# Softmax attention in paired strips, with its first steps placed behind the last gated layers, in a one-core audio tower

## The chip, the cores and the metric

The kernel runs on one core of a Trainium2 chip. The metric is device time in microseconds, of one launch that computes everything from inputs in memory to the output in memory. Engines are TensorE (PE, with its weight loads PEld), VectorE (DVE), ScalarE (ACT), GpSimd (POOL) and SyncE (SP), each with an in-order queue of its own; they meet through semaphores. All data is fp32.

## The reference

Eight sequences of 375 frames go through five stages. Cut to what matters (`T` = 371 frames after the first convolution, width 128, 8 heads of 16):

```
h = relu(conv5(x))                                    # (8, 371, 128)
h = h + gated_attention(layernorm(h))                 # "gated layers"
# the part that the change is about:
x1 = layernorm(h)
q, k, v = x1 @ Wq + bq, x1 @ Wk + bk, x1 @ Wv + bv    # 8 heads of 16
attn = softmax(q k^T / sqrt(16))                      # 371 x 371 per head and sequence
t = layernorm(x1 + (attn v) @ Wo + bo) * g + b
idx, gw = argmax / max of softmax(t @ gate_W + gate_b)
h = h + gw * expert_idx(t)                            # 8 experts, gelu
h = h + linear_attention_4_layers(layernorm(h))
h = h + top2_of_8_experts(layernorm(h))
```

The softmax is the ordinary one: exponentials, divided by their sum over the keys.

## The kernel before, in words

**Gated layers.** Work is laid out feature by time: 128 partitions are features, the free axis is time. Four sequences at a time have a lane; a lane is a set of buffers in `big` of width `W1` and two PSUM banks, `bank1(l, 0..1)` = banks 2l and 2l + 1. `in_pairs` (line 350) runs a generator `stage` on each engine for four pairs of lanes: pair i starts 13 steps after pair i - 1 and has 25 parts, one a step (64 steps in all), so two pairs are under way most of the time, and in the last 13 steps only the last pair (sequences 6 and 7, lanes 2 and 3, banks 4 to 7) is. Its parts on PE in those steps are: swaps, turns of keys and of u and v, similarity, k times v, two chunks of the gated product, centring, variance, and the output projection. Each engine issues the same step order; what a part needs it waits for by semaphore. DVE ends a pair with convolution taps and `h_done`.

**Softmax, sequence by sequence.** Behind `in_pairs`, each engine waits for `h_done` of all sequences and for `pads2` (POOL's clearing of padding, line 569 on), does a little setup (`kq_bias`, the fold of `wo`), and then walks the same list, `softmax_parts` (line 259). An entry such as `("exp", n, u, h)` means for PE its scores and for ACT its exponential. The list is a hand-written software pipeline: while sequence n has its exponentials, n + 1 has its maxima and n + 2 its norm, keys and queries, n - 1 its output projection and second norm, n - 2 its gating.

There are 8 heads: four strips r of 32 rows, each with an even and an odd head. Per sequence there are six groups u of two halves h.
- `max`: scores with queries in the output partitions, four matmuls with 32 rows and 371 columns, one for each strip, into banks 0 to 3. DVE reduces all four banks in one instruction (line 1601). The negated maxima go through a transpose (`shift`) into a spare row of the queries, so that the key scores come out already shifted.
- `exp`: key scores, keys in the output partitions. A half h covers strips 2h and 2h + 1, two key tiles of 186 columns each, into banks 4 and 5 (both halves the same two banks). ACT takes the exponential of both banks in one instruction (line 1288).
- `pv`: value product, four matmuls with 32 output columns for each key tile x, bank 6 (line 865). The denominators are matmuls of the exponentials with ones into the other half of bank 6 (line 874). For four of the six groups POOL first adds the two key tiles (line 606), so one denominator tile is enough; for the other two PE does both tiles.
- `heads`: reciprocal by Ln and Exp on ACT, product on DVE. All else (`mean`, `var`, `keys`, `queries`, `wo`, `var5`, `values`, `turn`) is full 128-row matmuls in bank 7.

An fp32 matmul shows in the trace as two matmul instructions and two weight loads. Most matmuls have line 668, that of the helper `project`; the tile shape tells them apart. A row of the timeline merges adjacent matmuls of one line and shows the first one's shape: in the loop, `x16` with 371 columns is a maximum of all four strips and a key half behind it.

**Behind softmax.** DVE routes tokens to experts in two halves; the first runs beside sequences 5 to 7. In the last sequence POOL's loop puts three row sends (line 580) ahead of each of its four additions. The experts' weights (`ffn`, 3 blocks) are sent for by SP once `h_done` is complete and are used some 300 us later.

Of the kernel before, what the change touches and what calls it, by code (L numbers as in the profile page):

```python
# [149 lines left out]
def audio_tower(nc, cst_d, xcol_d, gat_d, smx_d, w1_d, b1_d, w2_d, b2_d, lay_d, gate1_d, wa_d, wb_d, wc_d, out_d):  # L150
# [4 lines left out]
    GROUPS = 6  # L155

# [3 lines left out]
    FREE = FW + 3 * E * FCH * P  # L160
    with ExitStack() as ctx:
# [38 lines left out]
        ffn = [big[:, FW + i * EF:FW + (i + 1) * EF].rearrange("p (e f) -> p e f", e=E) for i in range(3)]  # L200
# [22 lines left out]
        for name, w in (("x1", 4 * TP), ("q", 3 * 2 * TP), ("k", 3 * 2 * TP), ("vz", 2 * TILES * HEADS * ROW),  # L223
                        ("xc", TP), ("sq4", TP), ("rstd4", TP), ("o", TP), ("rec", HQ), ("r", TP), ("sq5", TP),
# [3 lines left out]
        assert c2.n <= BIG  # L228
# [29 lines left out]

        def softmax_parts():

            for n in range(-2, SEQ + 2):
                yield from there_only(
                    ("exp", n, 0, 0), ("pv", n - 1, 5, 0), ("turn", n - 2), ("max", n + 1, 1), ("exp", n, 0, 1),
                    ("pv", n - 1, 5, 1), ("mean", n + 2),
                    ("exp", n, 1, 0), ("heads", n - 1, 1), ("max", n + 1, 2), ("exp", n, 1, 1), ("pv", n, 0, 0),
                    ("var", n + 2), ("pv", n, 0, 1),
                    ("exp", n, 2, 0), ("wo", n - 1), ("pv", n, 1, 0), ("x1", n + 2), ("max", n + 1, 3), ("exp", n, 2, 1),
                    ("pv", n, 1, 1), ("square", n - 1),
                    ("exp", n, 3, 0), ("keys", n + 2), ("pv", n, 2, 0), ("max", n + 1, 4), ("exp", n, 3, 1),
                    ("pv", n, 2, 1), ("queries", n + 2),  # L270
                    ("exp", n, 4, 0), ("heads", n, 0), ("var5", n - 1), ("max", n + 1, 5), ("exp", n, 4, 1),
                    ("pv", n, 3, 0), ("values", n + 1), ("pv", n, 3, 1),
                    ("shift", n + 1), ("exp", n, 5, 0), ("norm5", n - 1), ("pv", n, 4, 0), ("exp", n, 5, 1),
                    ("max", n + 2, 0), ("pv", n, 4, 1))
                if n == 5:
                    yield "place", 0

        def there_only(*parts):
            return [p for p in parts if 0 <= p[1] < SEQ]
# [27 lines left out]
        assert cf.n <= BIG  # L307
# [9 lines left out]
        cr0 = route_columns(c2.n, TT // 2, B0)  # L317
        cr1 = route_columns(FREE + L4 * c4.n, TT, B1)
        assert cr0.n <= BIG and cr1.n <= BIG
# [30 lines left out]
        def in_pairs(program):  # L350
            pairs = [program(g, pair) for g in range(G1) for pair in ((0, 1), (2, 3))]
            for t in range(BEHIND * (len(pairs) - 1) + PARTS):
# [183 lines left out]
        def _(pool):  # L536
# [30 lines left out]
            pool.wait_ge(sem("h_done"), L1 + SEQ)  # L567
# [27 lines left out]
            for n in range(SEQ):  # L595
                for i, u in enumerate((0, 1, 3, 4)):
                    if n == SEQ - 1:
                        pool.wait_ge(sem("slots"), 1)
                        for j in range(3 * i, 3 * i + 3):
                            send_row(N0, j, j)  # L600
# [7 lines left out]
            pool.wait_ge(sem("slots"), 2)  # L608
            pool.wait_ge(sem("rows_sent"), 16 * TT // 2)
            for j in range(TT // 2, TT):  # L610
                send_row(N0, j, j)
# [51 lines left out]
        def _(pe):  # L663
# [18 lines left out]


# [116 lines left out]
            in_pairs(stage)  # L800
# [3 lines left out]
            pe.wait_ge(sem("pads2"), 1)  # L804
            pe.wait_ge(sem("smx_loaded"), 48)

# [5 lines left out]
            def place(bank, choices, tiles):  # L812


                pe.wait_ge(sem("choices"), choices)
                w = E * (tiles.stop - tiles.start)
# [1280 lines left out]
```

## Time and profile before

| | |
|---|---|
| median of 3 runs | 1468.11 us (1465.28 to 1470.11) |
| profiled execution, its own time | 1470.46 us |
| span of that execution | 1468.7 us |
| mean granted TensorE clock | 0.909 |
| busy: PE, PEld | 1241.1, 780.7 us |
| busy: DVE, ACT, POOL | 793.4, 611.8, 300.9 us |

The span runs from the first to the last instruction of one profiled execution. Busy time is the union of an engine's instructions; matmuls overlap in the array, so a mean duration times a count is more than busy time. In a timeline row the bracket is the idle time of the engine before it, and what ended it.

### The profile page before, as it was taken

The numbers are of one execution on the slowest core, as the hardware profiler recorded it, in microseconds if no ns is written. First come the engines' busy times: TensorE is split into PE (matmuls) and PEld (weight loads), VectorE is DVE, ScalarE is ACT, GpSimd is POOL, SyncE is SP. The second block draws the span as 40 slices with busy tenths as digits, with TensorE's granted clock in tenths as the row PEclk, the third lists the DMA queues.
The fourth block names the chain that finished last, engine by engine and source line by source line (L and its number), as shares of the span: only waits on it lengthen the run. The fifth ranks groups of instructions, "written<-read, shape, count | busy, mean of one in ns | idle before, by whom it ended". The sixth has DMA issues, their size and how long they took to land.

```text
span 1468.7 us, 32027 instructions
## 1 busy us (share of the span) xinstructions
PE 1241.1 (85%) x12548; PEld 780.7 (53%) x12549; DVE 793.4 (54%) x1579; ACT 611.8 (42%) x1072; POOL 300.9 (20%) x333
## 2 busy tenths in 40 slices
PE   5788796769999999699778998878899877999992
PEld 3455464425555555377445555555555544666661
DVE  2686967444555561344456566566766554333335
ACT  3554454313454443244245454544544442333330
POOL 1211202001121124303322121111223405004106
PEclk9899998957999997699779999989999998999995
DMA  7000000040000000122140000000000002112112
GB/s 256 17 0 1 0 1 0 0 186 1 2 1 2 1 1 23 43 58 64 42 175 2 19 18 5 16 17 2 18 14 29 24 6 64 46 36 73 55 36 86
DMA packets 38056, 53.01 MB, mean 36 GB/s; under 512 B 4369, under 2 KB 32017, under 8 KB 36529
## 3 DMA queue, kind: packets, MB, share of 16 engines
q1 hardware_dynamic: 33328, 41.85, 8.4%
q0 software_dynamic: 4608, 9.45, 2.2%
q8 instruction: 91, 1.49, 0.4%
q14 instruction: 29, 0.23, 0.0%
HBM read 34.01 MB, written 17.27 MB: 35 GB/s over the span
## 4 chain that ended last, share of the span: by engine, by line
PE 68%; DVE 16%; ACT 7%; issue 5%; POOL 3%; DMA 1%; DVEq 0%; SPq 0%; POOLq 0%; ACTq 0%
PE ps L668 36%; PE ps L1000 6%; PE ps L990 3%; PE ps L1168 3%; PE ps L1047 3%; PE ps L865 3%; DVE big L1997 2%; POOL big L590 2%; PE ps L1165 2%; PE ps L769 1%; PE ps L766 1%; ACT big L1288 1%; PE ps L752 1%; PE ps L780 1%; DVE big L2018 1%
## 5 line engine op out<-in xcount | busy, mean ns | idle before, releaser
L668 PE MATMUL ps<-big 16*64 16x64 f32 (+6 forms) x4608 | 349.2, 313 | 31.0 <-ACT big L1288 7.2
L668 PEld LDWEIGHTS ps<-big 16*64 16x64 f32 (+4 forms) x4608 | 182.9, 155 | 139.5 <-issue 95.0
L668 PE MATMUL ps<-big,cst 128*128 128x376 f32 (+3 forms) x400 | 164.2, 537 | 64.0 <-ACT big L1217 20.1
L668 PEld LDWEIGHTS ps<-big,cst 128*128 128x128 f32 x400 | 75.1, 210 | 125.2 <-issue 44.3
L1288 ACT ACTIVATE big<-ps 128x744 f32<-128x744 f32 (+1 forms) x96 | 75.9, 790 | 119.2 <-PE ps L668 119.2
L590 POOL DMA_INDIRECT big<-slot_y,slot_no x72 | 68.1, 945 | 256.9 <-DMA slot_y<-big 236.1
L1000 PE MATMUL ps<-big 128*128 x832 | 110.6, 276 | 2.3 <-DVE big L1807 1.0
L1997 DVE TENSOR_TENSOR big<-ps,cst 128x768 f32<-128x768 f32 x64 | 58.3, 953 | 97.7 <-PE ps L668 97.7
L668 PE MATMUL ps<-big,lay 128*128 128x376 f32 x256 | 99.5, 525 | 13.5 <-DVE big L2018 7.9
L1000 PEld LDWEIGHTS ps<-big 128*128 128x128 f32 x832 | 101.2, 192 | 3.6 <-issue 3.6
L1601 DVE TENSOR_REDUCE big<-ps 128x4 f32<-128x1484 f32 (+1 forms) x48 | 81.8, 1703 | 35.8 <-PE ps L668 35.6
L631 POOL TENSOR_TENSOR big<-big 128x376 f32<-128x376 f32 x32 | 26.5, 827 | 335.5 <-DVE big L1969 335.5
L606 POOL TENSOR_TENSOR big<-big 128x744 f32<-128x744 f32 x32 | 48.0, 1500 | 220.5 <-ACT big L1288 220.5
L580 POOL DMA_INDIRECT slot_x<-big,slot_no x72 | 69.6, 967 | 94.5 <-DVE tile_expert L1753 74.4
L1355 ACT ACTIVATE big<-ps 128x512 f32<-128x512 f32 x104 | 61.3, 590 | 53.2 <-PE ps L990 53.2
L1796 DVE COPY big<-ps 128x128 f32<-128x128 f32 x102 | 29.3, 287 | 92.6 <-PE ps L968 92.6
L557 POOL TENSOR_TENSOR big<-big,cst 128x371 f32<-128x371 f32 x32 | 37.7, 1207 | 201.3 <-ACT big L1217 201.3
L668 PEld LDWEIGHTS ps<-big,lay 128*128 128x128 f32 x256 | 47.9, 202 | 57.2 <-DVE big L2018 27.1
L1367 ACT ACTIVATE big<-ps,lay_shift 128x376 f32<-128x376 f32 x64 | 36.8, 575 | 96.9 <-PE ps L1168 66.6
L1351 ACT ACTIVATE big<-ps 128x512 f32<-128x512 f32 x64 | 38.2, 597 | 84.6 <-PE ps L668 84.6
L1371 ACT ACTIVATE big<-ps,cst 128x376 f32<-128x376 f32 x80 | 45.2, 566 | 52.4 <-PE ps L668 51.7
L990 PEld LDWEIGHTS ps<-cst,big 128*128 128x128 f32 x416 | 49.2, 142 | 29.7 <-issue 29.5
(224 smaller groups left out, 2091.8 us busy)
## 6 DMA issues: line engine op xcount, KB each, us to landing
big<-slot_x SPq DMA_DIRECT2D x26, 256.0 KB, 2.8
slot_y<-big SPq DMA_DIRECT2D x26, 256.0 KB
lay<-in_lay SPq DMA_DIRECT2D x8, 581.0 KB, 3.7
slot_x<-h_all SPq DMA_DIRECT2D x4, 1024.0 KB, 12.7
big<-in_w SPq DMA_DIRECT2D x2, 2048.0 KB, 10.3
big<-in_xcol SPq DMA_DIRECT2D x8, 289.8 KB
big<-in_b SPq DMA_DIRECT2D x1, 2048.0 KB, 17.0
big<-in_wa SPq DMA_DIRECT2D x1, 2048.0 KB, 7.9
```

The costliest lines, as they stand in the source:

```text
L580: pool.indirect_dma_start(out=slot_x[0:n_tiles * P, :], out_offset=by_slot(slot_no[:, column:column + 1]), in_=rows[:, j, :], in_offset=No ...
L590: pool.indirect_dma_start(out=fetched[:, q, :], out_offset=None, in_=slot_y[0:n_tiles * P, :], in_offset=by_slot(slot_no[:, at:at + 1]))\
L606: nc.gpsimd.tensor_tensor(s_buf("ex2", u % 3, 2).rearrange("p (r q) -> p r q", r=STRIPS), both[:, :, 0, :], both[:, :, 1, :], ALU.add).the ...
L668: return mm(out, w, x, start=True, stop=True)
L865: mm(ps[6][strip(r), 0:HQ], vz_of(n)[0:m, v:v + ROW], ex_of(u, r, r + 1)[0:m, x * HQ:(x + 1) * HQ], start=(u % 3 == 0 and x == 0), stop=(u ...
L990: last = nc.tensor.transpose(ps[4 + u % 2][:, f * P:(f + 1) * P], hid[:, u, f * P:(f + 1) * P], K("ident"))
L1000: last = mm(ps[7][:, 0:P], hidt[:, u, f * P:(f + 1) * P], ffn[1 + stage][:, bass.ds(e, 1), f * P:(f + 1) * P].rearrange("p e f -> p (e f)" ...
L1288: go(ex_of(u, 2 * h, 2 * h + 2)[0:m, :].rearrange("p (r c) -> p r c", r=2), psum[0:m, 4 * 512:6 * 512].rearrange("p (r c) -> p r c", r=2)[ ...
L1355: go(hidt[:, u, :], ps[4 + u % 2][:, :], ACT.Copy).then_inc(sem("hidt_kept"), 1)
L1371: go(l_buf(l, "r1")[:, 0:NT], bank1(l, b)[:, 0:NT], ACT.Ln, bias=eps).then_inc(sem(name + "_rstd"), 1)
L1601: nc.vector.tensor_reduce(spare, psum[0:m, 0:4 * 512].rearrange("p (r c) -> p r c", r=4)[:, :, 0:T], AX_X, ALU.max, negate=True).then_inc( ...
L1997: last = tt(l_buf(l, "sm").rearrange("p (r x q) -> p r x q", r=4, q=HALF)[:, 2 * half:2 * half + 2], strips[:, 2 * half:2 * half + 2, 0:TP ...
```

## The change

- **Paired strips.** A new entry `("scores", n, u, h)` replaces `exp` and `max` in the loop. PE issues key tile 0 of half h (strips 2h, 2h + 1), then the maximum scores of the other two strips of a group one ahead (`max_beside`), then key tile 1. DVE reduces two banks instead of four, twice as often.
- **Denominators.** `SUMMED = 0`: POOL's loop of additions is empty, PE makes denominators of both key tiles in `sums`, after the next half's scores. The value product does both key tiles at once. POOL's row sends stand in one run.
- **The ramp.** `in_pairs` takes a second function and calls it with the entries of `TAIL` in the last 13 steps (on ACT and DVE one step later than on PE). So setup, the norm, keys, queries of sequences 0 and 1, the values of 0 and five of the six groups of maxima of 0 are issued behind the parts of the last gated pair, in banks 0 to 3. Their buffers lie in what were lanes 0 and 1, and POOL's clearing waits for sequences 4 and 5 only.
- **Buffers.** `xc`, `sq4` and `rstd4` are doubled; `ffn` moves to the end of `big`.

```diff
+        TAIL = ([("setup", 0), ("mean", 0), ("mean", 1)], [], [("var", 0), ("var", 1)], [("x1", 0), ("x1", 1)], [],
+                [("keys", 0), ("keys", 1), ("queries", 0), ("queries", 1)], [], [("values", 0)],
+                both_halves(0, 0), both_halves(0, 1), both_halves(0, 2), both_halves(0, 3), both_halves(0, 4))
         def softmax_parts():
-            for n in range(-2, SEQ + 2):
-                yield from there_only(
-                    ("exp", n, 0, 0), ("pv", n - 1, 5, 0), ("turn", n - 2), ("max", n + 1, 1), ("exp", n, 0, 1),
-                    ("pv", n - 1, 5, 1), ("mean", n + 2),
-                    ("exp", n, 1, 0), ("heads", n - 1, 1), ("max", n + 1, 2), ("exp", n, 1, 1), ("pv", n, 0, 0),
-                    ("var", n + 2), ("pv", n, 0, 1),
...
+            yield from both_halves(0, 5) + [("shift", 0)] + both_halves(1, 0)
+            for n in range(SEQ + 2):
+                s = lambda u, h: ("scores", n, u, h)
+                yield from there_only(
+                    s(0, 0), ("pv", n - 1, 5), ("heads", n - 1, 1), ("turn", n - 2), s(0, 1), ("mean", n + 2),
+                    s(1, 0), ("pv", n, 0), s(1, 1), ("sums", n, 0), ("var", n + 2),
+                    s(2, 0), ("pv", n, 1), ("wo", n - 1), ("x1", n + 2), s(2, 1), ("sums", n, 1), ("keys", n + 2),
+                    ("square", n - 1),
+                    s(3, 0), ("pv", n, 2), ("heads", n, 0), s(3, 1), ("queries", n + 2),
+                    s(4, 0), ("pv", n, 3), s(4, 1), ("sums", n, 3), ("var5", n - 1),
+                    s(5, 0), ("shift", n + 1), ("pv", n, 4), s(5, 1), ("sums", n, 4), ("values", n + 1), ("norm5", n - 1))
+        def max_beside(n, u, h):
+            return (n + 1, u + 1, 1 - h) if u + 1 < GROUPS else (n + 2, 0, 1 - h)
-        def in_pairs(program):
+        def in_pairs(program, part=None, behind=0):
...
+                k = t - (steps - len(TAIL)) - behind
+                for what, n, *at in TAIL[k] if part and k >= 0 else ():
+                    part(what, n, at)
-            pool.wait_ge(sem("h_done"), L1 + SEQ)
+            pool.wait_ge(sem("h_done"), L1 + SEQ - 2)
+            def max_scores(n, u, h):
+                qt, par = u // 2, u % 2
+                at = n * 2 * GROUPS + 2 * u + 1 - h
+                if u > 0:
+                    pe.wait_ge(sem("maxes"), at - 1)
...
+                    elif h == 1:
+                        pe.wait_ge(sem("values"), 1)
+                    elif n > 0:
+                        pe.wait_ge(sem("shifted"), n)
+                q, k, m = of_pair("q", n)[:, par, :], of_pair("k", n)[:, par, :], in_tile(qt)
+                for r in (2 * h, 2 * h + 1):
+                    last = project(ps[r][0:m, 0:T], q[strip(r), qt * P:qt * P + m], k[strip(r), 0:T])
+                last.then_inc(sem("scores"), 1)
+            def key_scores(n, u, h, x):
+                par, j = key_tiles(u)[x]
...
+                for i in range(2):
+                    r = 2 * h + i
+                    last = project(ps[4 + i][0:m, x * HQ:(x + 1) * HQ], k[strip(r), j * P:j * P + m], q[strip(r), a:a + HQ])
+            def softmax_part(what, n, at):
...
+                    if n < SEQ:
+                        key_scores(n, u, h, 0)
+                    if s < SEQ and (s, g) > (1, 0):
+                        max_scores(s, g, other)
+                    if n < SEQ:
+                        key_scores(n, u, h, 1)
...
+            in_pairs(stage, softmax_part)
...
+            in_pairs(stage, softmax_part, 1)
-                    nc.vector.tensor_reduce(spare, psum[0:m, 0:4 * 512].rearrange("p (r c) -> p r c", r=4)[:, :, 0:T], AX_X,
-                                            ALU.max, negate=True).then_inc(sem("maxes"), 1)
+                banks = psum[0:m, 2 * h * 512:2 * (h + 1) * 512].rearrange("p (r c) -> p r c", r=2)
+                nc.vector.tensor_reduce(spare, banks[:, :, 0:T], AX_X, ALU.max, negate=True).then_inc(sem("maxes"), 1)
```

## Rows read from the trace of the kernel before

**Rows 1.** The page: busy time, share and instructions of each engine.

```profile
PE 1241.1 (85%) x12548; PEld 780.7 (53%) x12549; DVE 793.4 (54%) x1579; ACT 611.8 (42%) x1072; POOL 300.9 (20%) x333
```

**Rows 2.** Busy time by stretch; columns are named in the first line.

```profile
core 0: us, PE busy (x) PEld busy (x) DVE busy (x) ACT busy (x) POOL busy (x), PEclk, DMA share, GB/s
245.00:294.00 49.00, 37.28 (x154) 24.81 (x154) 23.55 (x47) 14.04 (x24) 1.41 (x6) 0.85 0.00 1
297.00:334.00 37.00, 25.81 (x79) 9.99 (x79) 16.57 (x18) 7.11 (x11) 0.00 (x0) 0.50 0.42 177
413.80:445.30 31.50, 29.59 (x337) 17.67 (x337) 16.40 (x20) 15.51 (x26) 6.00 (x4) 1.00 0.00 1
559.00:579.00 20.00, 19.82 (x144) 11.26 (x146) 1.86 (x4) 7.31 (x13) 11.38 (x11) 0.53 0.08 28
```

**Rows 3.** ACT's exponentials (line 1288): duration least/median/most, first and last start.

```profile
L1288 ACT ACTIVATE big<-ps x96: 772/791/794, 336.9 to 583.5; 128x744 f32<-128x744 f32 x64, 115x744 f32<-115x744 f32 x32
```

**Rows 4.** Timeline, last gated pair and ramp: start, duration, engine, line, operation, count.

```profile
242.57 1.76 DVE L1567 TENSOR_TENSOR h_all<-big 128x371 f32<-128x371 f32 x2
...
266.28 0.81 PE L766 MATMUL ps<-big 128*128 128x384 f32 x2
...
272.79 5.25 PE L780 MATMUL ps<-big,cst 128*128 128x371 f32 x16 [1.09 <-DVE big L1533]
...
277.88 2.66 PE L788 MATMUL ps<-big,cst 128*128 128x371 f32 x8
...
283.07 4.46 PE L795 MATMUL ps<-big,gat 128*128 128x371 f32 x8 [2.54 <-DVE big L1547]
...
291.54 0.99 DVE L1567 TENSOR_TENSOR h_all<-big 128x371 f32<-128x371 f32 x2
...
295.02 0.69 DVE L1577 TENSOR_SCALAR kq_bias<-smx,cst 128x1 f32<-128x1 f32 x4 [2.49 <-POOL big L573]
```

**Rows 5.** Timeline of the softmax loop around sequence 3, columns as in rows 4.

```profile
423.63 0.94 PE L668 MATMUL ps<-smx,big 128*128 128x128 f32 x6
...
424.50 0.52 PE L865 MATMUL ps<-big 128*32 128x186 f32 x8
...
426.16 0.93 DVE L1606 TENSOR_TENSOR big<-ps,big 128x742 f32<-128x742 f32 x1 [0.94 <-PE ps L920]
...
430.04 0.90 PE L668 MATMUL ps<-big 32*128 32x186 f32 x8
...
430.87 0.52 PE L865 MATMUL ps<-big 115*32 115x186 f32 x8
430.99 0.79 ACT L1288 ACTIVATE big<-ps 128x744 f32<-128x744 f32 x1 [1.43 <-PE ps L668]
...
431.64 0.55 PE L944 MATMUL ps<-cst,big 128*128 128x128 f32 x3
...
432.69 1.54 PE L668 MATMUL ps<-big 32*128 32x371 f32 x16
...
441.61 0.89 PE L668 MATMUL ps<-big,smx 128*128 128x371 f32 x2
...
442.43 0.52 PE L865 MATMUL ps<-big 128*32 128x186 f32 x8
...
442.88 1.54 PE L668 MATMUL ps<-big 32*128 32x371 f32 x16
...
444.35 0.52 PE L865 MATMUL ps<-big 128*32 128x186 f32 x8
```

**Rows 6.** TensorE's matmuls running between 436.18 and 436.31 us, by shape.

```profile
L668 PE MATMUL ps<-big 32*128 32x371 f32 x2 | 0.6, 574 | 0.0
L668 PE MATMUL ps<-big 32*128 32x186 f32 x4 | 0.5, 316 | 0.0
```

**Rows 7.** Groups by line and shape, whole span: busy, mean ns, idle before.

```profile
L1601 DVE TENSOR_REDUCE big<-ps 128x4 f32<-128x1484 f32 x32 | 54.5, 1703 | 28.4 <-PE ps L668 28.2
...
L606 POOL TENSOR_TENSOR big<-big 128x744 f32<-128x744 f32 x32 | 48.0, 1500 | 220.5 <-ACT big L1288 220.5
```

**Rows 8.** Who waited for whom, 382 to 510 us: total, times, longest.

```profile
PE ps L668 <- ACT big L1288: 3.4, 8, 0.5
```

More of the change, by code:

```diff
@@ L199, in audio_tower @@
         EF = E * FCH * P
-        ffn = [big[:, FW + i * EF:FW + (i + 1) * EF].rearrange("p (e f) -> p e f", e=E) for i in range(3)]
+        ffn = [big[:, FFN + i * EF:FFN + (i + 1) * EF].rearrange("p (e f) -> p e f", e=E) for i in range(3)]
         def vec(t, cols, name, i=0):
@@ L348, in audio_tower @@
         PARTS, BEHIND = 25, 13
-        def in_pairs(program):
+        def in_pairs(program, part=None, behind=0):
             pairs = [program(g, pair) for g in range(G1) for pair in ((0, 1), (2, 3))]
-            for t in range(BEHIND * (len(pairs) - 1) + PARTS):
+            steps = BEHIND * (len(pairs) - 1) + PARTS
+            for t in range(steps + behind):
                 for i, pair in enumerate(pairs):
@@ L594, in _ @@
             pool.wait_ge(sem("zeroed"), 64)
[L595 to L600, printed above, removed]
+            for n in range(SUMMED):
+                for u in (0, 1, 3, 4):
                     both = ex_of(u, 0, STRIPS).rearrange("p (r x q) -> p r x q", r=STRIPS, x=2)
@@ L681, in _, with place, strip @@
             pe.wait_ge(sem("pads1"), L1 + 1)
+            def place(bank, choices, tiles):
+                pe.wait_ge(sem("choices"), choices)
+                w = E * (tiles.stop - tiles.start)
+                for i, name in enumerate(("before", "ones")):
+                    last = project(ps[bank][:, i * w:(i + 1) * w], K(name), hot[:, tiles, :])
+                last.then_inc(sem("place"), 1)
+            def strip(r):
+                return slice(r * ROW, (r + 1) * ROW)
+            def max_scores(n, u, h):
[3 more added lines that the diff above has]
+                    pe.wait_ge(sem("maxes"), at - 1)
+                else:
+                    for name in ("keys_even", "keys_odd", "queries_even", "queries_odd"):
+                        pe.wait_ge(sem(name), max(n + 1, 2))
+                    if h == 1 and n > 0:
+                        pe.wait_ge(sem("maxes"), at - 1)
+                    elif h == 1:
[6 more added lines that the diff above has]
+                last.then_inc(sem("scores"), 1)
@@ L1339, in _ @@
+            for what, n, *at in softmax_parts():
+                softmax_part(what, n, at)
             gate_exp(1)
@@ L1768, in _ @@
             for what, n, *at in softmax_parts():
-                part(what, n, at)
-                if what == "exp" and (n, *at) > (5, 0, 0):
+                softmax_part(what, n, at)
+                if what == "scores" and (n, *at) > (5, 0, 0):
                     next(routing, None)
```

619 lines of the change are left out of this document (309 added, 310 removed).

## The prediction

> **What bounds the kernel now.** I read the page first, then busy time by stretch, then the timelines of the gated layers' end and of one period of the softmax loop. TensorE (PE) is the fullest engine, 1241 of 1468.7 us [rows 1]. The table by stretch splits what the change touches into three. From 245 to 294 us the last pair of gated lanes runs alone, PE busy 37.3 of 49 us. From 297 to 334 us comes softmax's ramp, 25.8 of 37 us at granted clock 0.50, the lower level (1.2 GHz). From then on it is the loop: one sequence per 31.5 us, PE busy 29.6 at clock 1.00 [rows 2]. The first exponential starts at 336.9, the last at 583.5 [rows 3]; the last gated output leaves VectorE (DVE) at 291.54 + 0.99 = 292.5 [rows 4]. So the ramp is 44.4 us of serial chain, and the loop is bound by PE's queue. The experts and lanes behind it aren't edited and stay.
>
> **What a group of matmuls costs PE.** I price by start to start in the loop [rows 5]:
> - key scores of one half (8 instructions on two 32-row strips): 430.04 to 430.87, 0.83;
> - maximum scores plus such a half (16): 442.88 to 444.35, 1.47;
> - the value product of one key tile (8): 442.43 to 442.88, 0.45; with its denominator, or two value tiles (16): 430.87 to 431.64, 0.77; so two tiles with both denominators 0.77 + 2 x 0.31 = 1.39;
> - a full projection: 441.61 to 442.43, 0.82; turn with logits: 431.64 to 432.69, 1.05; values: 423.63 to 424.50, 0.87, and the shift's six transposes I take at the same.
>
> One sequence before: the key halves and maxima are five groups of a half alone (0.83), five of 1.47, and one run of half, maximum, half (1.47 + 0.62 = 2.09), sum 13.6. Value groups are 4 x 0.45 + 8 x 0.77 = 7.96. Full-array work is 6 x 0.82 + 1.05 + 2 x 0.87 = 7.71. Together 29.2; the period is 31.5, so 2.3 are waits.
>
> **Paired strips.** After, each of the 12 halves runs key tile, half a maximum on the other two strips, key tile. That is 2 x 186 columns beside 371, so if the two strip pairs run side by side the group still costs 0.83 and the maxima vanish: 12 x 0.83 = 9.96, 3.6 less. That strips overlap across groups too, the window 436.18 to 436.31 shows: two 371-column matmuls of a maximum run beside 186-column key matmuls, whose group stands ahead of it in the queue and isn't through [rows 6]. Here the Trainium skill speaks against: "TensorE: Matmul & The Clock Gate", in its part on tile positions, says that matmuls start in program order and only weight loads are pulled ahead. By it the second key tile would start behind the maximum's second pass and the median come to about 1448 instead of 1436; the rival "in order" has its price from rows.
>
> **Denominators.** PE now makes all of them: twelve value tiles and twelve denominator tiles a sequence, 2 x 1.39 + 8 x 0.77 = 8.94, 1.0 more. GpSimd's 32 additions of 1.50 us go [rows 7]. They lay beside PE: in the loop PE itself waited for ACT's exponentials (3.4 us in four periods) [rows 8] and for DVE, not for GpSimd; gain 0. In the last sequence GpSimd's row sends stood between them, but PE's work there is stretched by its clock, not by GpSimd; 0 again.
>
> **Other engines.** A maximum over 1484 columns takes 1.70 us [rows 7]; a half I take as the shift's addition over 742, 0.93 [rows 5]. 12 x 0.93 = 11.2 against 10.2, DVE 17.4 a period: not the bound. ACT keeps its 15.5 [rows 2]. But each half has its exponential in series: 430.04 to the exponential's start at 430.99, 0.95, its 0.79, and as short a hand-over back, together 1.80 from start to start [rows 5]. Slots with less PE work stall: scores with mean or with queries 1.65, scores with a doubled value product 1.60 (two of these), so 2 x 0.15 + 2 x 0.20 = 0.7. The mean's square stands ahead of the next exponential in ACT's queue: 0.5. Of the 2.3 us of waits before I keep 0.6 (odd keys and queries, heads). Waits 1.8, work 9.96 + 8.94 + 7.71 = 26.6: period 28.4, 3.1 less. Bounds: no waits at all 26.6 (4.9 less); all waits of before plus the new ones 26.6 + 2.3 + 1.2 = 30.1 (1.4 less).
>
> Seven sequences (0 to 6) have a maximum beside them: 7 x 3.1 = 22 saved. Sequence 7 has none before or after, but 1.0 us more of denominators, mostly at the 0.53 clock that this stretch has [rows 2]: 1.5 given back. **Loop: -20** (bounds -8 and -33).
>
> **The ramp.** Its steps now stand behind the parts of the last gated pair, in the same in-order queues; I walked what each pushes back.
> 1. PE's setup waits for the pads. Sequences 4 and 5 are done at 242.57 + 1.76 = 244.3; the clearing takes 2.3 to 2.5 (DVE waited 2.49 for it) [rows 4]: 246.8, when PE has just sent its third swap. Then two means on PE, 1.4 of setup and 1.1 of subtractions on DVE, ACT's table load and two squares, and only then the variances: the turn of u and v starts 4.0 later. Nothing covers it, for this pair is alone.
> 2. Four key and query projections, 2.5; values 0.8. Their halves on ACT and DVE lie in gaps. Sum with 1: 7.3.
> 3. The first maximum waits for DVE's copy of the values, queued behind its gating of the first chunk: the next part's matmuls, at 266.28 now [rows 4], start 3.2 later.
> 4. From here two half maxima follow each part on PE, each waiting for DVE to reduce the one before, which DVE does only behind its own share of the part: 0.93 + 0.06 + 0.93 + 0.77 = 2.7 behind DVE's last instruction. Against PE's present starts 272.79, 277.88 and 283.07 [rows 4] that makes 3.1, 3.9 and 3.1.
>
> Sum 20.6: the last gated output moves from 292.5 to 313.1. Behind it remain, at full clock: DVE's two reductions 1.9, a half maximum 0.96, two reductions 2.0 less the overlap of the first, the fold 0.2, the sixth row of maxima 0.9, two reductions 1.9, the shift's transposes 0.95, its addition 1.0, key scores 0.95: about 9.9; at half clock 12.5 (ramp matmuls take 1.6 there); I take 11.5. First exponential at 325 against 336.9. **Ramp: -12.** Bounds: full clock throughout -15.5 (1.6 here, 1.9 in the output projection); the slip half as large -22, half as large again with clock 0.5 -1. ACT's two extra table loads fall in its idle time.
>
> The rest (the weights' new place, doubled buffers, row sends in one run) costs nothing: the weights are used 300 us after they are sent for, and half the rows still leave before the loop ends.
>
> **Sum.** The profiled execution took 1470.5 us (span 1468.7), 2.4 above the median of the runs, 1468.1. -20 - 12 = -32: profiled 1438, median **1436**.
>
> **Rivals.**
> - *In order* (chance 0.10): the second key tile waits for the maximum's second pass: 0.16 + 0.31 + 0.31 + 0.20 = 0.98 a group, 0.15 x 12 = 1.8 a sequence; loop -20 + 12.6 = -8; 1448. For: each fp32 matmul is two passes in one queue. Against: [rows 6].
> - *Evacuation* (0.10): ACT and DVE, not PE, set the slots. The floor of 12 x 1.80 = 21.6 lies under PE's 26.6; it needs ACT's other 6 us in series too: 27.6 plus waits of 2.3 + 1.2 = 31.1. Loop -1; 1455. For: ACT and DVE both empty PSUM in every slot. Against: ACT is busy 15.5 of 31.5.
> - *Serial strips* (0.04, the slower side): three sub-groups run one after another, 1.47 each: 17.6 + 8.94 + 7.71 + 1.8 = 36.1, +4.6 a sequence; 32 + 1.5 - 12 = +22; 1490. It decides from 1.21 us a group on, where the loop loses what the ramp gains. Against: [rows 6].
> - *The slip eats the ramp* (0.06): steps 3 and 4 at twice their price, ramp +1; 1449. For: in-order queues couple all engines here.
> - *Clock and waits both good* (0.10): loop -33, ramp -15.5; 1420.
>
> The forecast itself, 1424 to 1447, has 0.60. The range over the cases, leaving out serial strips and the ends: **1420 to 1456**. About 0.3% is what a measurement of this kernel can tell from no change: faster 0.93, same 0.03, slower 0.04 (serial strips; the same from an evacuation bound without the ramp's gain).
>
> **What would show it.** Key groups 0.83 long with 371-column matmuls inside and a period near 28.4 (30.2 if in order, 36 if serial); PE idle behind mean and queries; no additions on GpSimd; the last gated output near 313, the first exponential near 325. Wrong if the period stays above 30.5 or the gated end slips beyond 325.

## The result and the profile after

| | before | after |
|---|---|---|
| median of 4 runs each, taken in turn | 1469.11 us (1465.28 to 1474.44) | 1447.4 us (1445.85 to 1450.98) |
| profiled execution, its own time | 1470.46 us | 1450.98 us |
| its span | 1468.7 us | 1449.2 us |

The ratio is 0.9853, with a 95% interval of [0.9817, 0.989]: faster by 1.5%, 21.7 us. The forecast was 1436, 32 us less than before. The time lies in the range, toward its slow end, and just outside the forecast's own 1424 to 1447. The same kernel on another chip ("changed, again" below) took 1445.29 beside 1472.84 of the kernel before, 28 us less, so the gain is 22 to 28 us.

The page after, in the form of [rows 1]:

```profile
PE 1233.0 (85%) x12804; PEld 778.6 (54%) x12805; DVE 792.2 (55%) x1627; ACT 612.7 (42%) x1074; POOL 252.0 (17%) x301
```

GpSimd lost 49 us of work and the time did not follow it. The lines by group tell when the exponentials (now line 1256) ran, as [rows 3] did, and how long half a maximum takes:

```profile
L1256 ACT ACTIVATE big<-ps x96: 770/791/792, 336.4 to 568.8; 128x744 f32<-128x744 f32 x64, 115x744 f32<-115x744 f32 x32
L1524 DVE TENSOR_REDUCE big<-ps x96: 917/932/934, 287.8 to 530.5; 128x2 f32<-128x742 f32 x64, 115x2 f32<-115x742 f32 x32
```

The first exponential starts at 336.4 (before 336.9), the last at 568.8 (before 583.5). So the first exponential came 0.6 us earlier, and the loop gave 14.1. Busy time by stretch answers to [rows 2]: the last gated pair, what remains of the ramp, one period of the loop, and the last sequence.

```profile
core 0: us, PE busy (x) PEld busy (x) DVE busy (x) ACT busy (x) POOL busy (x), PEclk, DMA share, GB/s
245.00:322.50 77.50, 55.60 (x208) 33.41 (x208) 36.76 (x74) 21.38 (x36) 2.87 (x9) 0.81 0.00 1
322.50:336.40 13.90, 10.64 (x46) 5.83 (x46) 8.30 (x12) 1.33 (x2) 0.00 (x0) 0.50 0.92 374
422.95:451.73 28.78, 27.48 (x377) 16.70 (x372) 16.76 (x26) 15.32 (x27) 0.00 (x0) 1.00 0.01 2
538.60:568.80 30.20, 28.29 (x261) 16.59 (x257) 2.41 (x6) 11.40 (x19) 11.71 (x12) 0.67 0.08 27
```

The period is 28.8 for 31.5, with PE busy 27.5 of it. The last gated pair now takes until 322.5 instead of 292.5, and PE is busy for only 72% of that stretch. Its timeline stands beside [rows 4]:

```profile
244.65 1.76 DVE L1717 TENSOR_TENSOR h_all<-big 128x371 f32<-128x371 f32 x2
...
278.23 1.21 PE L691 MATMUL ps<-big 32*128 32x371 f32 x8 [2.17 <-DVE big L1578]
...
288.82 2.44 PE L691 MATMUL ps<-big 32*128 32x371 f32 x8 [2.38 <-DVE big L1524]
291.19 7.73 PE L973 MATMUL ps<-big,cst 128*128 128x371 f32 x16
300.90 1.73 PE L691 MATMUL ps<-big 32*128 32x371 f32 x8 [1.99 <-DVE big L1524]
302.56 4.46 PE L981 MATMUL ps<-big,cst 128*128 128x371 f32 x8
310.55 2.45 PE L691 MATMUL ps<-big 32*128 32x371 f32 x8 [3.53 <-DVE big L1524]
312.93 4.61 PE L988 MATMUL ps<-big,gat 128*128 128x371 f32 x8
...
323.43 2.42 PE L691 MATMUL ps<-big 32*115 32x371 f32 x8 [5.89 <-DVE big L1524]
```

The `x8` rows of 371 columns on 32 rows are the two half maxima behind each part. PE waits 2.17 us for DVE's copy of the values (line 1578), then 2.38, 1.99 and 3.53 for DVE's reductions (line 1524) ahead of its next part, and the parts themselves are longer: the second gated chunk 7.73 for 5.25, the centring 4.46 for 2.66. Last, the loop around sequence 3, beside [rows 5]:

```profile
425.31 0.89 PE L691 MATMUL ps<-h_all,cst 128*128 128x371 f32 x2
...
426.26 0.91 PE L691 MATMUL ps<-big 32*128 32x186 f32 x12
427.10 0.84 PE L759 MATMUL ps<-big 128*32 128x186 f32 x16
...
428.12 0.91 PE L691 MATMUL ps<-big 32*128 32x186 f32 x12 [0.18 <-ACT big L1256]
428.96 0.84 PE L769 MATMUL ps<-big,cst 128*32 128x186 f32 x16
...
447.45 0.89 PE L691 MATMUL ps<-big 32*128 32x371 f32 x8 [0.75 <-DVE big L1547]
```

A group of key tile, half a maximum, key tile (`x12`) goes from 426.26 to 427.10, 0.84 us; before, the key tiles alone took 0.83. The bracket of the last row is a wait of PE for DVE's addition of the shift, which the forecast did not have.

Stage by stage, in the spans of the two profiled executions (a period runs from a sequence's first exponential to the next one's):

| | before | after | gain | forecast |
|---|---|---|---|---|
| last gated output done | 292.5 | 322.5 | | 313.1 |
| first exponential starts | 336.9 | 336.4 | 0.6 | 12 |
| period of sequence 0, 1 | 32.09, 30.47 | 29.19, 28.62 | 4.8 | 6.2 |
| periods of 2, 3, 4 | 31.51 each | 28.79, 28.78, 28.77 | 8.2 | 9.3 |
| period of 5 | 32.24 | 29.56 | 2.7 | 3.1 |
| period of 6 | 27.24 | 28.52 | -1.3 | 3.1 |
| sequence 7, first to last exponential | 29.99 | 30.25 | -0.3 | -1.5 |
| routing after it | 20.2 | 22.0 | -1.7 | 0 |
| unedited experts and lanes behind | 865.0 | 858.4 | 6.6 | 0 |

The rows sum to the span's 19.5 within rounding. A third of it was gained where nothing was edited; the last section comes back to that. And 2.1 us of the second row are not the ramp's: sequences 4 and 5, in work that was not edited, were done at 244.65 + 1.76 for 242.57 + 1.76. Without that the ramp gave 2.7. This start lies between 242.84 and 245.23 in the profiles of the changed kernels, so where two of them are compared below, up to 2.4 us can be of work ahead.

### The profile page after: what moved, and what is told of

Same layout as the page of the kernel before. It is cut to its first block, busy times and chain, and to the rows that moved or that the text cites. A ratio compares the mean times of both kernels' runs of the same rounds, so it can differ in the third digit from the quotient of the medians.

```text
span 1449.2 us, 32546 instructions
## 1 busy us (share of the span) xinstructions
PE 1233.0 (85%) x12804; PEld 778.6 (54%) x12805; DVE 792.2 (55%) x1627; ACT 612.7 (42%) x1074; POOL 252.0 (17%) x301
## 4 chain that ended last, share of the span: by engine, by line
PE 70%; DVE 15%; ACT 6%; issue 4%; POOL 3%; DMA 1%; SPq 0%; DVEq 0%; POOLq 0%; ACTq 0%
PE ps L691 36%; PE ps L1050 6%; PE ps L1040 3%; PE ps L1218 3%; PE ps L1097 3%; PE ps L769 2%; DVE big L2060 2%; POOL big L615 2%; PE ps L759 2%; ACT big L1256 2%; PE ps L1215 2%; PE ps L973 2%; PE ps L962 2%; PE ps L959 2%; PE ps L945 1%
## 5 line engine op out<-in xcount | busy, mean ns | idle before, releaser
L691 PE MATMUL ps<-big 16*64 16x64 f32 (+6 forms) x4608 | 331.5, 313 | 45.5 <-DVE big L1524 13.8
L691 PEld LDWEIGHTS ps<-big 16*64 16x64 f32 (+4 forms) x4608 | 169.6, 153 | 150.4 <-issue 97.6
L691 PE MATMUL ps<-big,cst 128*128 128x376 f32 (+3 forms) x400 | 161.1, 528 | 55.1 <-ACT big L1340 20.2
L1524 DVE TENSOR_REDUCE big<-ps 128x2 f32<-128x742 f32 (+1 forms) x96 | 88.6, 928 | 55.3 <-PE ps L691 41.6
L691 PE MATMUL ps<-big,lay 128*128 128x376 f32 x256 | 103.1, 538 | 13.7 <-DVE big L2081 7.9
L654 POOL TENSOR_TENSOR big<-big 128x376 f32<-128x376 f32 x32 | 26.5, 828 | 328.4 <-DVE big L2032 328.4
L1040 PE MATMUL ps<-cst,big 128*128 128x128 f32 x416 | 62.9, 274 | 0.0
```

The source lines that it names most:

```text
L691: return mm(out, w, x, start=True, stop=True)
L1040: last = nc.tensor.transpose(ps[4 + u % 2][:, f * P:(f + 1) * P], hid[:, u, f * P:(f + 1) * P], K("ident"))
L1524: nc.vector.tensor_reduce(spare, banks[:, :, 0:T], AX_X, ALU.max, negate=True).then_inc(sem("maxes"), 1)
```

## The experiments

All changed kernels below start from the changed one. Theory A is mine: the mechanism of the forecast with the sizes of the trace after. Kernels that ran on one chip shared the runs of the kernel before; its medians there were 1471 to 1474, so I compare by ratio and by stretches of the profile. Kernels run on different chips are compared with each other by ratio and by stretch only.

| kernel | median of its runs | ratio to before, 95% interval |
|---|---|---|
| changed | 1447.4 (1445.85 to 1450.98) | 0.9853 [0.9817, 0.989] |
| ramp behind the lanes | 1439.95 (1436.82 to 1448.99) | 0.9805 [0.9747, 0.9864] |
| no maxima beside the lanes | 1434.45 (1431.7 to 1436.16) | 0.9757 [0.9711, 0.9804] |
| DVE first | 1415.27 (1410.84 to 1420.07) | 0.9636 [0.959, 0.9683] |
| maximum last | 1442.28 (1442.05 to 1447.38) | 0.9809 [0.9765, 0.9852] |
| same strips | 1524.39 (1522.13 to 1528.27) | 1.0358 [1.0295, 1.042] |
| additions back on GpSimd | 1439.55 (1433.28 to 1443.95) | 0.9796 [0.9735, 0.9857] |
| idle work in the last sequence | 1449.06 (1446.61 to 1450.64) | 0.9849 [0.9789, 0.9909] |
| DVE first, idle work | 1403.64 (1401.34 to 1414.1) | 0.9564 [0.9495, 0.9633] |
| changed, again | 1445.29 (1443.18 to 1450.1) | 0.981 [0.9782, 0.9839] |
| DVE first, additions back | 1421.43 (1418.4 to 1426.2) | 0.9653 [0.9626, 0.968] |
| all three | 1395.41 (1392.37 to 1398.44) | 0.9465 [0.9438, 0.9492] |

**The ramp behind the lanes.** The same list of steps, run when the last gated pair is through:

```diff
+        BESIDE = False
...
-                for what, n, *at in TAIL[k] if part and k >= 0 else ():
+                for what, n, *at in TAIL[k] if part and k >= 0 and BESIDE else ():
                     part(what, n, at)
+            if part and not BESIDE:
+                for entries in TAIL:
+                    for what, n, *at in entries:
+                        part(what, n, at)
```

> The changed kernel with the whole ramp behind the last gated layer again (same steps, same order, none beside it); the paired-strips loop stays. Theory A (the overlap is eaten: what the ramp's steps gain beside the last gated pair, they take from that pair): the last gated output comes back to about 292 to 295 us, the serial ramp for two sequences takes about 42 us at the lower clock, the first exponential starts near 336 as in both kernels, and the total is within 3 us of the changed kernel's 1447. Rival B (the overlap did pay, and something else cost the missing 11 us): first exponential at 345 or later, total 1456 or more. The loop's period should stay 28.8 under both.

```profile
293.90:329.90 36.00, 28.63 (x96) 14.30 (x96) 20.39 (x34) 7.05 (x12) 0.00 (x0) 0.55 0.47 190
```

The lanes ended at 293.9, as before the change, and the first exponential came at 329.9: 36.0 us of ramp, where the kernel before had 44.4. Neither theory had that. So what the ramp's list brings is there without any overlap, and placing it beside the lanes costs 6.5 (336.4 against 329.9), of which 0.8 is work ahead of the change. Of the 8.4 us, 5.1 lie ahead of the first maximum (13.3 for 18.3, though the steps of two sequences lie there now; before, DVE stood 2.49 for GpSimd's clearing), and 3.6 from the first maximum to the shift (17.0 for 20.6), where PE fills two banks while DVE reduces the other two.

**No maxima beside the lanes.** The last five entries of `TAIL` are empty, and the maxima go to the head of `softmax_parts`:

```diff
-                both_halves(0, 0), both_halves(0, 1), both_halves(0, 2), both_halves(0, 3), both_halves(0, 4))
+                [], [], [], [], [])
+            for u in range(5):
+                yield from both_halves(0, u)
```

> The changed kernel with norm, keys, queries and values still beside the last gated pair, but all maxima behind it. Theory A (the coupling of the maxima through DVE's queue makes most of the slip): the last gated output at about 302 to 305 instead of 322.5; twelve half maxima behind it at 1.3 to 1.6 each and the shift take about 23, first exponential at 325 to 328, total 8 to 11 us under the changed kernel. Rival B (the slip comes from the projections and the setup wait, or from the clock): last gated output at 312 or later, first exponential at 336 or later, total the same or slower.

```profile
300.50:324.30 23.80, 20.71 (x78) 10.02 (x78) 13.69 (x17) 1.31 (x2) 0.00 (x0) 0.50 0.70 286
```

The setup, norm, keys, queries and values alone delay the lanes by 7.9 us (300.45 against 292.5); steps 1 and 2 of the forecast said 7.3. The first exponential comes at 324.3, 12 us earlier than with the maxima beside the lanes, 10.3 when the 1.8 us are allowed for by which the work ahead ended earlier. Both lie a little beyond Theory A's figures. So it is the maxima that cost.

**DVE first.** Only DVE's order is changed: from the values on (entries 7 to 12 of `TAIL`), it does softmax's step, the copy of the values and then the reductions of PE's half maxima, ahead of its own part of the lanes, not behind it.

```diff
-        def in_pairs(program, part=None, behind=0):
+        def in_pairs(program, part=None, behind=0, ahead=False):
+                k = t - (steps - len(TAIL)) - behind
+                early = ahead and k >= 7
+                for what, n, *at in TAIL[k] if part and early else ():
+                    part(what, n, at)
...
-                for what, n, *at in TAIL[k] if part and k >= 0 else ():
+                for what, n, *at in TAIL[k] if part and k >= 0 and not early else ():
...
-            in_pairs(stage, softmax_part, 1)
+            in_pairs(stage, softmax_part, 1, True)
```

> The changed kernel with one thing moved: from the values on, DVE does its softmax step ahead of its share of the gated part instead of behind it, so that PE's next half maximum finds the last one reduced. Theory A (the slip is the wait of PE for a reduction queued behind the gated part): PE's idle times of 2 to 6 us before these maxima go, the last gated output comes at 306 to 312 instead of 322.5, the first exponential at 320 to 326, total 9 to 15 us under the changed kernel. Rival B (the slip is PE's and DVE's own added work at the lower clock): within 4 us of the changed kernel.

Its timeline, same columns (lines are three later than after's):

```profile
284.03 0.91 PE L694 MATMUL ps<-big 32*128 32x371 f32 x8
285.19 5.25 PE L976 MATMUL ps<-big,cst 128*128 128x371 f32 x16 [0.25 <-DVE big L1686]
290.37 0.91 PE L694 MATMUL ps<-big 32*128 32x371 f32 x8
291.21 2.76 PE L984 MATMUL ps<-big,cst 128*128 128x371 f32 x8
293.90 0.91 PE L694 MATMUL ps<-big 32*128 32x371 f32 x8
296.20 2.76 PE L991 MATMUL ps<-big,gat 128*128 128x371 f32 x8 [1.40 <-DVE big L1700]
...
302.97 0.99 DVE L1720 TENSOR_TENSOR h_all<-big 128x371 f32<-128x371 f32 x2
```

The same rows as after's from 288.82 on. Up to the lanes' end no bracket names the reductions or the values' copy any more, and the groups are back at full-clock length: 0.91 for 2.44, 5.25 for 7.73, 2.76 for 4.46. The lanes end at 304.0, 18.6 earlier, the first exponential comes at 315.1, 21.3 earlier; 1.6 of each is work ahead of the change. That is more than Theory A said, and the whole kernel gains more still: 32 us by the ratios (0.9636 against 0.9853, the intervals well apart), 26 against the changed kernel's second ratio, 0.981. Sequence 7 also took 22.1 us in place of 30.3, at granted clock 1.00, and in the profiled execution the unedited work behind the last exponential took 8.3 less.

**Maximum last.** For the rival "in order": both key tiles are issued first, then the half maximum.

```diff
                     if n < SEQ:
                         key_scores(n, u, h, 0)
+                        key_scores(n, u, h, 1)
                     if s < SEQ and (s, g) > (1, 0):
                         max_scores(s, g, other)
-                    if n < SEQ:
-                        key_scores(n, u, h, 1)
```

> The changed kernel with the half maximum issued behind both key tiles instead of between them; strips unchanged (the maximum still on the other two). Theory A (each pair of strips has its own order, matmuls of free strips start ahead of older ones that wait for theirs): the key groups cost the same, period 28.8 (28.4 to 29.1), total within 2 us. Rival B (matmuls start in the order of the program): the maximum starts 0.47 us into the group and ends at 1.09 instead of 0.62, 12 times a sequence: period 33 or more, total at least 25 us slower.

The group stays as it was, though all eight instructions of 186 columns now stand ahead of the maximum, and the period is 28.7. The last two rows are the matmuls that run between 424.00 and 424.10 us, as in [rows 6]:

```profile
423.90 0.93 PE L691 MATMUL ps<-big 32*128 32x186 f32 x12
424.75 0.84 PE L759 MATMUL ps<-big 128*32 128x186 f32 x16
...
L691 PE MATMUL ps<-big 32*128 32x371 f32 x2 | 0.6, 575 | 0.0
L691 PE MATMUL ps<-big 32*128 32x186 f32 x2 | 0.4, 421 | 0.0
```

Two matmuls of the maximum run 0.1 us into the group, before most of the key scores ahead of them in the queue have started. Which of the two strip pairs stands first makes no difference to the period, so program order between them isn't what bounds the group. The median is 5 us lower with intervals that overlap; by stretch it is periods 0 and 6, 27.79 for 29.19 and 26.97 for 28.52, both at a higher granted clock (0.92 for 0.87, 1.00 for 0.94).

**Same strips.** Key tiles and maximum on the same two strips: in `key_scores` the strip becomes `r = 2 * (1 - h) + i`, and ACT's destination goes with it. All work and all results stay.

```diff
-                    r = 2 * h + i
+                    r = 2 * (1 - h) + i
...
-                    go(ex_of(u, 2 * h, 2 * h + 2)[0:m, :].rearrange("p (r c) -> p r c", r=2),
+                    go(ex_of(u, 2 - 2 * h, 4 - 2 * h)[0:m, :].rearrange("p (r c) -> p r c", r=2),
```

> The changed kernel with the pairing undone: each key half runs on the same two strips as the half maximum between its key tiles (the other two strips idle). Theory A (all of the loop's gain is the side-by-side run of two strip pairs): each of the 12 key groups grows from 0.83 us by 0.62 to 1.45, period 28.8 + 7.4 = 36.2, total 40 to 48 us slower than the changed kernel, so slower than the kernel before. Rival B (the gain came from smaller reductions and regrouping, and strips matter little): period under 31.5.

```profile
472.19 1.52 PE L691 MATMUL ps<-big 32*128 32x186 f32 x12
473.65 0.84 PE L769 MATMUL ps<-big,cst 128*32 128x186 f32 x16
...
465.29:500.92 35.63, 34.49 (x377) 21.25 (x373) 17.09 (x26) 15.85 (x26) 0.00 (x0) 1.00 0.01 1
...
321.80:393.40 71.60, 65.10 (x360) 36.05 (x362) 25.61 (x35) 14.39 (x20) 0.00 (x0) 0.50 0.24 96
```

The group takes 1.46 instead of 0.84 and the period 35.6 instead of 28.8, at the same clock and with the same instructions. Against the same groups run one after another, pairing is worth 6.85 us a sequence. The total is some 30 us beyond the expectation: PE's clock was low from 322 to 393 us (the last row; sequence 0 took 56.1 us) and again for most of 578 to 622 (sequence 6 took 50.5).

**The additions back on GpSimd.** `SUMMED = SEQ`: PE makes the second denominator tile for two groups of six only.

> The changed kernel with GpSimd's additions back (four of six groups, all sequences), so that TensorE makes one denominator tile there instead of two. Theory A (the denominators cost PE 0.31 a group, and PE is the bound in those slots): period 28.8 - 4 x 0.31 = 27.6, total about 8 to 10 us under the changed kernel; so that part of the change is a loss. Rival B (PE's time there is free, the exponentials' chain is the bound, or GpSimd's 1.5 us are late): period 28.5 or more, total within 3 us.

```profile
418.31:445.83 27.52, 26.22 (x345) 15.65 (x340) 16.76 (x26) 15.31 (x27) 6.01 (x4) 1.00 0.01 2
```

The period falls by 1.26, and PE's busy time by the same 1.26. So this part of the change is a loss of 1.26 us in each of the periods that PE bounds; in the loop before, PE never waited for GpSimd. It also tells what the new order is worth by itself: with GpSimd's additions in both kernels, the period is 27.5 for 31.5, 4.0 less, where the forecast had 3.1 + 1.0.

**Idle work in the last sequence.** In sequence 7 no maxima stand beside the key scores. Here two matmuls on the free strips take their place; nobody reads what they write.

```diff
+                    if n == SEQ - 1:
+                        q, k = of_pair("q", n)[:, 0, :], of_pair("k", n)[:, 0, :]
+                        for r in (2 * other, 2 * other + 1):
+                            project(ps[r][:, 0:T], q[strip(r), 0:P], k[strip(r), 0:T])
```

> The changed kernel with two idle matmuls added to each key group of the last sequence (maximum-like, on the free strips, into banks nobody reads), which gives that sequence the array work of the others. Theory A (the last sequence takes 30 us instead of 22 because PE, less filled, falls to the lower clock): the granted clock stays at 1.00 there, from its first to its last exponential 22 to 24 us instead of 30, total 5 to 9 us under the changed kernel. Rival B (the last sequence is bound by its chain, or the clock falls anyway): 29 us or more there, no gain.

```profile
539.15:561.60 22.45, 19.69 (x306) 12.37 (x301) 2.41 (x6) 11.36 (x20) 11.74 (x12) 1.00 0.11 37
713.00:1021.00 308.00, 266.20 (x4636) 167.28 (x4637) 188.89 (x369) 149.73 (x280) 50.43 (x68) 0.93 0.08 30
1021.00:1199.00 178.00, 148.76 (x2617) 93.20 (x2616) 107.83 (x213) 83.79 (x156) 44.42 (x44) 0.95 0.07 21
```

With more matmuls the last sequence took 22.4 us at granted clock 1.00 instead of 30.25 at 0.67. The total did not move: the unedited lanes (the last two rows) took 308.0 and 178.0 us, where the changed kernel had:

```profile
722.60:1027.00 304.40, 264.77 (x4544) 165.73 (x4544) 188.76 (x369) 149.03 (x279) 49.77 (x68) 0.93 0.08 31
1027.00:1201.50 174.50, 149.59 (x2714) 94.37 (x2713) 107.89 (x214) 84.15 (x157) 44.16 (x44) 0.95 0.07 21
```

That is 7.1 us given back of the 7.8 gained. Nothing shows that the idle matmuls caused it.

**DVE first, idle work.** Both, with some idle matmuls behind the last part of the lanes and ahead of the shift of sequence 0 as well (9 of 371 columns into a bank that nobody reads then).

```diff
+                    if n == 0:
+                        fill(2)
...
             in_pairs(stage, softmax_part)
+            def fill(times):
+                for _ in range(times):
+                    project(ps[6][:, 0:T], K("mean"), h3[:, 0, 0:T])
...
+            fill(7)
```

> DVE's softmax step ahead of its gated part (as in the run before), with the idle matmuls of the last sequence, and nine more: seven behind the last gated output projection, two ahead of the first shift. Theory A (what is left of the lower clock in the ramp and the last sequence is worth 3 to 6 us): the clock stays at 1.00 from 262 to 537 us but for short stretches, first exponential at 311 to 313 instead of 315, total 1408 to 1413. Rival B (the clock is granted by another rule than PE's idle time): first exponential at 315 or later, total 1414 to 1420 as without them.

```profile
246.00:300.40 54.40, 48.68 (x230) 30.48 (x230) 35.61 (x71) 21.40 (x36) 0.98 (x3) 0.96 0.00 1
302.00:308.80 6.80, 5.66 (x38) 2.99 (x38) 4.56 (x7) 0.03 (x1) 0.00 (x0) 1.00 0.93 388
```

The lanes end at 300.4 and the first exponential comes at 308.8, 27.6 us earlier than in the changed kernel; clock 1.00 in the last part of the ramp, where the changed kernel had 0.50. Against "DVE first" it is 6.3 us earlier, but only 2.8 of that lie behind the lanes' end, where the idle matmuls stand (8.3 us for 11.1). The lanes' end itself came 3.5 us earlier, ahead of any idle matmul of the ramp: the unedited work ahead ended 0.2 earlier, and setup to projections (steps 1 and 2 of the forecast) took 3.3 less, though nothing in them was changed. So the total, below what Theory A said, is in part not the idle work's.

**The changed kernel again**, to see whether its low-clock stretches belong to it or to one execution.

> The changed kernel, unaltered, once more. Theory A (the unedited stretch from the second routing to the second experts, 486 us before and 479 after, follows where its short low-clock stretches fall, and that is set by the kernel): it comes out at 477 to 481 again, the last gated output at 322 to 323, the median within 3 us of 1447. Rival B (it varies from execution to execution): it lies anywhere from 470 to 486.

Gated end 321.2, first exponential 335.0, sequence 7 30.2, lanes 479.1 us in all against 478.9 in the first profile. These stretches repeat to some 0.3 us; the part that differs is 1.4 us in work ahead of the change (sequences 4 and 5 done at 243.20 + 1.76 for 244.65 + 1.76). Two profiles of one kernel are little, though. Steps 1 and 2, reckoned from the end of the work ahead, delayed the lanes by 7.5 to 7.6 us in both, and in five other kernels that have them beside the lanes, but by 10.8 to 10.9 in "same strips", "idle work in the last sequence" and the two of "DVE first" without idle work; up to that point the first two of these issue what the changed kernel issues.

**DVE first, additions back.** `SUMMED = SEQ` on top of "DVE first", no idle work.

> DVE's softmax step first and GpSimd's additions back, no idle matmuls. If the gains add and the clock holds in the last sequence: 1405 to 1410. If the last sequence falls to the lower clock for 20 to 30 us, as it did in three of the kernels measured so far: 1412 to 1418. It tells what the idle matmuls are worth.

First exponential at 316.5, sequence 7 33.0 us, at a lower clock again. With less work for PE in the last sequence the gain of "DVE first" there is lost (22.1 us without the additions), and the total is that of "DVE first", 0.9653 beside 0.9636 with intervals that overlap, though each full period is 1.26 shorter.

**All three.** DVE first, idle work, additions back:

> The best version so far (DVE's softmax step first, idle matmuls in the last sequence and around the ramp) with GpSimd's additions back. Expected if the gains add: period 27.5 instead of 28.8, six sequences at 1.25 = 7.5 us less, 1394 to 1399. If the last sequence's denominators now wait for GpSimd or the clock falls there: 1400 or more.

```profile
308.90:334.40 25.50, 22.55 (x296) 13.24 (x300) 14.94 (x22) 12.92 (x19) 6.01 (x4) 1.00 0.38 158
389.30:416.80 27.50, 26.20 (x345) 15.65 (x337) 16.74 (x26) 15.31 (x26) 6.01 (x4) 1.00 0.01 2
499.20:521.30 22.10, 18.70 (x281) 11.57 (x277) 2.41 (x6) 11.32 (x19) 7.42 (x5) 1.00 0.01 2
```

Sequence 0, sequence 3 and sequence 7 all run at clock 1.00. 1395.41 us, 5.35% below the kernel before and the fastest of all. The kernel just above differs only in the idle work and ran on the same chip: 26 us more, 10.9 of them in sequence 7 (33.0 for 22.1).

## Why the prediction was right or wrong

**Paired strips: right.** Group 0.84 (said 0.83), period 28.8 (said 28.4). "Serial strips" falls with "same strips": that is what serial looks like, 1.46 a group (said 1.47) and 35.6 a period (said 36.1). "In order" falls, period 28.8 for 30.2 and no difference when the maximum stands last. "Evacuation" (31.1) falls too. The Trainium skill says in "TensorE: Matmul & The Clock Gate", in its part on tile positions, that matmuls start in program order; here the trace disagrees for strips of different rows: with the maximum last, two of its matmuls ran 0.1 us into a group of 0.85. The 0.4 above 28.4 is in part the unforeseen wait of 0.75 for the shift's addition; four slots at 1.84 to 1.86 (said floor 1.80) stand against it as foreseen. 

**"Seven sequences ... 7 x 3.1 = 22": the step that failed in the loop, by 7.3.** Periods 2 to 5 gave 2.7 each, 0 and 1 together 4.8 (sequence 0 had granted clock 0.87; at 1.00, in "DVE first, idle work", it took 26.5 for 29.2), and period 6 gave nothing. There is no sequence 8, so beside 6 no norm, keys or queries are made. It took 27.24 before, and 27.20 in "DVE first" at the same clock; the first row is the kernel before's, the second that of "DVE first", the third the changed kernel's:

```profile
526.25:553.49 27.24, 25.71 (x325) 16.38 (x326) 17.76 (x29) 12.58 (x21) 7.57 (x6) 1.00 0.01 4
```

```profile
487.60:514.80 27.20, 24.57 (x377) 16.22 (x375) 15.64 (x35) 12.82 (x20) 0.00 (x0) 1.00 0.01 2
```

```profile
510.06:538.58 28.52, 26.07 (x377) 17.03 (x373) 15.60 (x35) 12.84 (x21) 0.00 (x0) 0.94 0.01 2
```

PE's busy time fell by 1.1 us and the period kept its length. PE's waits for exponentials (total, times, longest) in these two stretches, before and in "DVE first":

```profile
PE ps L668 <- ACT big L1288: 0.9, 3, 0.4
PE ps L694 <- ACT big L1259: 2.6, 6, 1.0
```

In six of its twelve slots the exponentials of "DVE first" start 1.84 to 1.86 apart, the round from key scores to exponential and back, which pairing doesn't shorten. In the others PE's work still counts: with the additions back on GpSimd period 6 is 26.56. The changed kernel's 28.52 has clock 0.94 on top. I priced seven sequences by the one that is full. Sequence 7 lost 0.3, where 1.5 was said. Loop -14.1 for -20, inside its bounds.

**Denominators: right in size** (said 1.0, measured 1.26 a period), and right that GpSimd's release gives nothing back. So the loop would be better without it. In the last sequence it isn't so simple: with "DVE first", without the additions 22.1 us at clock 1.00, with them back 33.0 at 0.56.

**The ramp: the mechanism right, step 4 mis-sized.** Against the starts of [rows 4], with 2.1 us taken off that the work ahead of the change ran later in this execution:

| step | said | measured |
|---|---|---|
| 1 and 2, setup to projections | 7.3 | 7.5 |
| 3, values copy | 3.2 | 3.5 |
| 4, maxima coupling | 10.1 (3.1, 3.9, 3.1) | 16.9 (5.3, 6.3, 5.2) |
| behind the lanes, to the first exponential | 11.5 | 13.8 |

That 1 and 2 came out is in part luck: the turn of u and v started 5.6 us later (said 4.0) and then took 2.8 us for 4.0, and the same steps cost 10.8 to 10.9 in four other kernels. The step that failed is 4: "2.7 behind DVE's last instruction" took each matmul at full-clock length. From 287 us on the granted clock was 0.73, and 0.50 behind 322.5. Between the changed kernel and "DVE first" the lanes' end differs by 18.6 us. From the start of the second chunk to that end it is 12.5 of them: PE's waits 4.1 ((1.99 + 3.53) against 1.40) and longer groups 8.4 (7.73 - 5.25, 4.46 - 2.76, 4.61 - 2.76, and 1.73 + 2.45 - 2 x 0.91). Ahead of it are 6.0: 2.1 of wait, 1.5 of a longer maximum, and 2.4 in the parts before. The 2.4 are the wait for the values' copy (2.2), longer matmuls beside the first chunk (2.0) and work ahead of the change (1.6), less 3.3 that "DVE first" lost in steps 1 and 2, where nothing was moved. In all, the turned order took away 8.4 of waits and 11.9 of longer matmuls. I call the place in DVE's queue the cause, as shown, since moving softmax's step there took both away; how much of the clock would come back with the waits left in place was not tried.

The rival "the slip eats the ramp" (0.06, 1449) is nearer to the ramp than the forecast: the ramp gained 2.7, where that rival said a loss of 1 and the forecast a gain of 12. But it wanted steps 3 and 4 at twice their price (26.6); they came to 20.4, and the stretch behind the lanes cost 2.3 more than said.

**Not in the forecast:** 6.6 us gained in unedited work behind, 2.1 lost in unedited work ahead, and 1.7 lost in routing. Without these the change is worth 16.8 us of the profile's 19.5, 2.7 of ramp and 14.1 of loop. I had called the stretch behind unmoved, so that the total came near is in part luck. The routing took 22.0 us at granted clock 0.58 in the changed kernel, 20.3 at 0.69 before and 19.7 at 0.70 in "DVE first".

## What to carry to other kernels

Before putting a step beside others in in-order queues, ask on each engine which of the two someone else is waiting for, and issue that one first: doing the values' copy and five groups of reductions ahead of the lanes' part, on DVE alone, brought the first exponential 20 us forward and took 26 to 32 us off the time, where the whole change had taken 22 to 28. Price a moved step at the clock of the stretch that it makes, not at that of the stretch that it comes from. And take the change apart on the chip: of its three parts here one was worth 4.0 us a sequence, one cost 1.3 a sequence, and one, the ramp beside the lanes, came out some 6 us behind the ramp placed plainly after them, until one engine's order was turned round.

## What the runs showed of the hardware that was not expected

- Matmuls on different 32-row strips ran side by side whichever stood first in the queue (group 0.84 and 0.85, period 28.8 and 28.7), on the same strips one after another (1.46, 35.6).
- The granted clock was at its lower level over a stretch in which PE was nearly full: 0.50 over 71.6 us with PE busy 65.1, in "same strips". PE's idle time alone does not tell where the clock is low, and no run here shows what does.
- More matmuls made a stretch shorter. Sequence 7 took 30.25 us at clock 0.67 with 261 matmul records and 22.4 at 1.00 with 306. "DVE first" had 1.00 there with no idle work, 22.1 us. "Additions back" had 0.59:

```profile
528.19:559.90 31.71, 29.58 (x237) 17.05 (x233) 2.41 (x6) 11.43 (x19) 9.27 (x8) 0.59 0.02 5
...
514.80:536.90 22.10, 19.53 (x261) 12.37 (x257) 2.41 (x6) 11.35 (x20) 11.71 (x12) 1.00 0.11 37
```

The first row is of "additions back on GpSimd", the second of "DVE first". The second has the same matmuls as the changed kernel's own 30.20 us row, so the stretch's own work did not decide it; what did, no run shows.

- Unedited lanes, the same instructions each time, took 478.9 and 479.1 us in two profiles of the changed kernel, 486.0 with "idle work in the last sequence", 475.1 with "all three" and 470.0 with "additions back". The kernel before took 485.7 at granted clock 0.94, the changed kernel 478.9 at 0.93, so the mean clock alone does not give the time. Of the difference in the whole unedited stretch behind the routing (849.3 to 865.7 us) nearly all is in these lanes. Why it falls so stays open. It is worth about 1% here and hides or feigns small gains: judge an edit by its own stretch as well as by the total.
